# Attention's apply matmuls in two halves by columns, between the score matmuls

## The diff under test

The apply of a block is done in two halves of 256 query columns: the first behind the second score of the next block, the second behind the fourth. The first block of a unit, which starts the accumulation, keeps all 512 columns and comes where the first half does. A probability buffer counts as used after the second half.

```diff
-            def apply(u, kb):
+            def apply(u, kb, part):
+                if kb == 0 and part == 1:
+                    return
                 if kb == 0:
                     if u > 0:
                         pe.wait_ge(out_read, u)
                     else:
                         pe.wait_ge(out_cleared, 1)
-                pe.wait_ge(probs_ready, u * STEPS + (kb + 1) * GH)
+                if part == 0:
+                    pe.wait_ge(probs_ready, u * STEPS + (kb + 1) * GH)
+                columns = slice(part * N // 2, (part + 1) * N // 2) if kb else slice(0, N)
                 for at, h in enumerate(SCORE_HEADS):
                     n = u * STEPS + kb * GH + at
-                    nc.tensor.matmul(out_ps[32 * h:32 * h + VW], v[:, kb, unit_at(u)[0] * GH + h], probs[:, n % PROBS],
-                                     start=(kb == 0), stop=(kb == CPB - 1)).then_inc(probs_used, 1)
+                    done = nc.tensor.matmul(out_ps[32 * h:32 * h + VW, columns], v[:, kb, unit_at(u)[0] * GH + h], probs[:, n % PROBS, columns],
+                                            start=(kb == 0), stop=(kb == CPB - 1 and part == 1))
+                    if part == 1 or kb == 0:
+                        done.then_inc(probs_used, 1)
...
                         if at % 2 == 0:
                             beside(n + LEAD)
-                    if kb > 0:
-                        apply(u, kb - 1)
-                    elif u > 0:
-                        apply(u - 1, CPB - 1)
-            apply(UNITS - 1, CPB - 1)
+                        elif kb > 0:
+                            apply(u, kb - 1, at // 2)
+                        elif u > 0:
+                            apply(u - 1, CPB - 1, at // 2)
+            for part in range(2):
+                apply(UNITS - 1, CPB - 1, part)
```

## What the kernel has to compute

```python
q, k = q * cos + rotate_half(q) * sin, k * cos + rotate_half(k) * sin   # 16 heads, 8 values each
scores = einsum('bhqd,bhkd->bhqk', q, k) / sqrt(8)
attn = softmax(scores, axis=-1)
out = einsum('bhqk,bhkd->bhqd', attn, v)
x = layernorm(x + out @ wo.T + bo)
...
```

## Where the time went without the edit

| what | value |
|---|---|
| time, median of 3 | 429.92 us |
| profiled execution: its own time | 431.69 us |
| profiled execution: span of the slowest core | 429.9 us |
| TensorE busy | 369.2 us (86%) |
| VectorE busy | 265.4 us (62%) |
| ScalarE busy | 244.7 us (57%) |
| reduction of maxima, L394 | 256 x 680 ns, 158.0 us busy |
| exponentials, L343 | 256 x 603 ns, 133.1 us busy |
| apply, L484 | 512 x 600 ns, 67.5 us busy |

### Profiler output for the unedited kernel

One profiled execution on the slowest core, in us unless ns is written; L12 is line 12 of the kernel. 1 busy time (PEld: TensorE's weight loads), 2 busy tenths in 40 slices (PEclk: granted clock), 3 DMA queues, 4 the chain that ended last, 5 costly groups with the idle time before them and its releaser, 6 DMA issues. The chain is left out here.

```text
span 429.9 us, 6048 instructions; the slowest of 8 cores (423.5 to 429.9 us)
## 1 busy us (share of the span) xinstructions
PE 369.2 (86%) x2138; PEld 216.0 (50%) x2138; DVE 265.4 (62%) x586; ACT 244.7 (57%) x477; POOL 76.1 (18%) x96
## 2 busy tenths in 40 slices
PE   3988899999999999999883589579999999967771
PEld 1534353333333333333220557459999999965331
DVE  0479999999999999994000053545345554793336
ACT  1169448888888888888882043245543457622432
POOL 2520000010102033101010311233332242412000
PEclk9599859999999999999999699899999999985855
DMA  6000055100000000000000000000000000000000
GB/s 176 8 0 3 0 183 179 51 27 3 27 3 27 3 27 2 27 3 27 3 26 10 17 0 2 1 2 0 2 2 1 2 2 0 2 0 2 1 0 24
DMA packets 10560, 9.35 MB, mean 22 GB/s; under 512 B 4929, under 2 KB 7649, under 8 KB 10402
## 3 DMA queue, kind: packets, MB, share of 16 engines
q1 hardware_dynamic: 9666, 7.85, 6.2%
q10 hardware_dynamic: 864, 1.12, 0.9%
HBM read 8.44 MB, written 0.33 MB: 20 GB/s over the span
## 5 line engine op out<-in xcount | busy, mean ns | idle before, releaser
L394 DVE TENSOR_REDUCE b_half_max<-b_max_ps 128x1 f32<-128x512 f32 x256 | 158.0, 680 | 7.5 <-PE b_max_ps L448 5.6
L343 ACT ACTIVATE b_early<-b_score_ps 128x512 f32<-128x512 f32 x256 | 133.1, 603 | 35.2 <-PE b_score_ps L515 34.8
L515 PE MATMUL b_score_ps<-b_q,b_k 64*128 64x512 f32 x256 | 92.1, 455 | 6.1 <-ACT b_early L343 5.9
L448 PE MATMUL b_max_ps<-b_k,b_q 64*128 64x512 f32 x256 | 82.4, 459 | 2.5 <-ACT b_q L300 1.1
L515 PEld LDWEIGHTS b_score_ps<-b_q,b_k 64*128 64x128 f32 x256 | 41.3, 187 | 85.8 <-ACT b_early L343 77.3
L484 PE MATMUL b_out_ps<-b_early,b_v 128*9 128x512 f32 x512 | 67.5, 600 | 0.0
L448 PEld LDWEIGHTS b_max_ps<-b_k,b_q 64*128 64x128 f32 x256 | 42.5, 192 | 17.2 <-DVE b_half_max L394 9.6
L254 POOL TENSOR_TENSOR held_attended<-b_outs,a_xt 128x512 f32<-128x512 f32 x8 | 10.2, 1276 | 190.1 <-DMA a_xt<-inverse_rows 190.1
L1051 DVE SCALAR_TENSOR_TENSOR d_state<-d_state,held_keep,d_ps 128x512 f32<-128x512 f32 x14 | 10.5, 747 | 30.6 <-PE d_ps L1128 29.6
L890 ACT ACTIVATE d_qkv<-d_ps 128x256 f32<-128x256 f32 x32 | 11.9, 383 | 29.7 <-DVE d_by_sin L963 29.7
L389 DVE RECIPROCAL b_inverted<-b_by_token 128x16 f32<-128x16 f32 x8 | 2.0, 245 | 33.6 <-DMA b_by_token<-b_outs 33.6
(11 more groups left out here) (167 smaller groups left out, 511.4 us busy)
## 6 DMA issues: line engine op xcount, KB each, us to landing
a_xt<-inverse_rows SPq DMA_DIRECT2D x8, 256.0 KB
b_wqkv<-in_wqkv SPq DMA_DIRECT2D x1, 1536.0 KB, 9.4
b_early<-in_cos ACTq DMA_DIRECT2D x2, 256.0 KB, 6.4
a_xt<-in_xT SPq DMA_DIRECT2D x2, 256.0 KB, 6.1
b_early<-in_sin ACTq DMA_DIRECT2D x2, 256.0 KB, 9.3
b_q<-b_shift_t SPq DMA_DIRECT2D x32, 4.0 KB
held_w<-in_w SPq DMA_DIRECT2D x2, 256.0 KB, 7.8
held_residual<-in_x SPq DMA_DIRECT2D x1, 512.0 KB, 4.1
```

Of the source, the lines that this page charges most:

```text
L343: nc.scalar.activation(probs[:, n % PROBS], score_ps[:, n % BANKS], ACT.Exp, scale=float(1.0 / np.sqrt(np.float32(HD)))).then_inc(probs_re ...
L394: nc.vector.tensor_reduce(half_max[:, u % 2, qb, keys, at:at + 1], max_ps[:, bank_of("max", m)], AX.X, ALU.max).then_inc(max_read, 1)
L448: nc.tensor.matmul(max_ps[:, bank_of("max", m)], q[rows_of(hh), pair_of(j, hh), first:first + P], k_[rows_of(hh), pair_of(j, hh), keys * N ...
L515: nc.tensor.matmul(score_ps[:, n % BANKS], k_[rows_of(h), pair_of(j, h), kb * P:(kb + 1) * P], q[rows_of(h), pair_of(j, h), half * N:(half ...
```

## Measured

The kernel now needs 1.2% less time.

The changed kernel takes 424.74 us, median of 4 runs (423.62 to 425.8), against 429.8 us for the kernel before, also the median of 4: a ratio of 0.9882, 95% interval 0.9859 to 0.9906. That is 5.06 us less.

A forecast was written before the change was run, and what follows sets the result against it. It took TensorE and ScalarE waiting on each other in turn, no engine full, to bound the loop at 2.60 us a block. 429.9 - 3.5 - 2.5 = 423.9 us; predicted 424.0 us, range 420.8 to 428.8.

The forecast's parts named there:

- The main cause: Loop blocks: the whole apply delays the next score 0.98 us, ScalarE waits 0.53 us; a half should block 0.55 us.
- a cap that did not hold: Blocks with maxima: VectorE's idle time allows at most about 0.12 us a block, 6 us over 52 blocks.
- The last twelve blocks: Loop's end, no maxima left: ScalarE idles 1.7 us in ten, some 5 us over 30 us; 2.5 us taken as gain.
- The stretch with maxima: The 52 blocks in which maxima run: 3.5 us taken as gain, out of at most 6 us.
- next in line: Blocks with maxima: VectorE limits next, busy 2.48 us a block, idle 4.3 us before maxima in 100 us.
- a limit on TensorE too: Each block: two halves add 0.12 us of TensorE work, less than the 0.39 us it waits before its fourth score.
- unit boundaries would keep some: Unit boundaries: the apply waits earlier for ScalarE's output copy, keeping part of the 6 us; no separate size given.
- The price of the cut: Each half apply: 0.12 us for loading weights plus half of 0.86 us, 0.55 us; two halves 1.10 us.
- The rival that did not come: Apply in the loop: a half costs say 0.8 us, 0.1 us net over 64 blocks, 436 us; slower outcome given 0.13.

## Review

### Why the prediction was right, and which terms were off

**The main cause, as predicted.** The whole apply of four heads kept TensorE from starting a score for 0.98 us. By then ScalarE had worked off its three score banks, so it waited 0.53 us in nearly every block. Cut in two with scores between, each half blocks for 0.55 us, the figure that the prediction worked out. It takes both parts: with the whole apply moved behind the second pair the kernel took 438.39 us, with both halves left together at the old place 428.84 us (no difference), and with the halves apart 424.74 us. ScalarE's waits for scores fell from 34.8 to 17.4 us. The forecast, 424.0 us in a range of 420.8 to 428.8, held. That the sum came within 1 us is in part luck: of its two terms one was taken too large, under a cap that did not hold, and the other a little too small.

**The last twelve blocks: right, a little small.** 2.5 us were forecast, 2.9 came (30.8 to 27.9 us from the last maximum to the last exponential). A block there went from 2.58 to 2.23 us, with ScalarE's four exponentials at 2.07 us and a wait of 0.16 in place of 0.52. The 2.5 us were a chosen half of ScalarE's idle time; the share that came was set by two odd blocks, with the last transposes and the output copy, which gave back about 1.5 of the 4.2 us that twelve such blocks would save.

**The stretch with maxima: mechanism right, bound wrong, term too large.** The prediction named VectorE as next in line, since it idled only 4.3 us in 100 us, capped the gain at 0.12 us a block and took 3.5 us. It got 2.15 us, and not for that reason.

- VectorE was not the limit, before or after. With reductions of half the columns a unit (eight blocks) of the kernel before stayed at 21.33 us, and that of the changed kernel went from 20.97 to 20.86 only. It is close behind, though: 32 reductions at 0.62 us fill 19.8 us of a unit. An engine that gets work just as fast as it finishes it looks full without setting the time.
- The new limit is TensorE. Its step from half to half, 1.21 us, is 0.66 us for two scores and two maxima and 0.55 us for half an apply; with a quarter of the columns in place of a half (and half-length reductions) the step fell to 1.00 us and the kernel to 407.14 us. So a plain block saved 0.16 us, more than the cap.
- The prediction had a limit on TensorE too, 0.39 us of waiting a block less 0.12 us for the second half, and that was mis-sized. The 0.39 us are idle time of its weight loads. An estimate from the changed kernel's step, two times 0.66 us of scores and maxima and 0.98 us of apply, makes 2.30 of the 2.59 us: 0.29 us to spare. Less the 0.12 us, that leaves 0.17, about the 0.16 measured.
- Most of that was given back. The prediction had said that unit boundaries would keep some, as the apply waits earlier for ScalarE's copy of the output, but not how much; the transposes it did not have. The block with the transposes of the shift now costs 1.05 us above a plain block, where it cost 0.46: TensorE's slack had probably hidden part of it, and that is used up; no run parts this out. The block in which the output is copied out lost 0.35 us, as the first apply of a unit stands earlier and waits for ScalarE's copy. Of 1.3 us saved in eight blocks, 0.36 us a unit is left.
- The wait for the copy is not the whole loss there. With that one apply behind the fourth pair of score and maximum the wait vanished, but the unit gained only 0.2 us, half of it in the step before the transposes, and the kernel took 423.32 us, too near 424.74 to part by the times: a whole apply behind four pairs is the old blockade again.

**The price of the cut: right in size, wrong in cause.** The prediction charged 0.12 us for the weights of each half. Two halves side by side cost nothing more than one whole, 0.98 us to the next score in both. The 0.12 us comes once for each run of applies between scores, not with the cut. The matmuls of scores and maxima have 64 rows by 128 columns, those of the apply 128 rows and a narrow column group. The Trainium skill, TensorEngine Tiling (Array Packing), section Key Properties, says that a change of tiling mode, unlike a change of tile, drains TensorE. The traces agree with that: the 0.12 us appears where scores follow an apply and not between applies. That the drain is its cause was not tried.

**The rival that did not come.** That a half might cost 0.8 us, for 436 us, is ruled out by the 0.55 us measured. Its sum was off, too: 0.6 us less 0.39 is 0.2 us a block, which over 64 blocks makes about 443 us.

**The transposes, which the prediction left out.** They add 0.95 us to the step they stand in, with full reductions (2.16 us against 1.21), with half-length ones (2.16) and with the quarter of the columns (1.95 against 1.00), so it is not VectorE's reductions nor the length of the apply. The starts on TensorE show where it goes: 0.53 us to the transposes, and 0.42 us to one score that stands alone between a half apply and the transposes, where in a plain step a score and a maximum start together. That the score would cost nothing beside a maximum is read from these rows; no run moved the transposes.

### What to carry to other kernels

Where one engine works in program order for two others, a long run of one kind starves the engine whose buffers are shortest: cut the run below the time that the buffers last, and put the other kind of work between the pieces, since here neither the cut nor the move did it alone. Before naming the next limit by its idle time, ask whether the engine is full because it is slow or because it is fed at its own speed; shortening its work tells. And look for the odd blocks, as slack that the steady block loses was often hiding them.

### What the runs showed of the hardware

- The time from an apply to the next score runs in a straight line with its columns: 0.34 us for 128, 0.55 for 256, 0.98 for 512, that is about 0.21 us for 128 columns (four heads side by side, FP32) and 0.12 us once.
- Twice as many matmuls of half the columns, side by side, took the same 1.05 us as the eight long ones, weight loads included.
- A reduction of 128x512 FP32 from PSUM shows 680 ns, yet 22 in a row took 13.62 us, one every 0.62 us: neighbours overlap, so the count times the mean overstates the load.
